# Half rows of the adjacency cast by their own loads in the edge and attention stages of a four-layer graph network on one core

**Profiler page.** The page is one execution under the profiler, slowest core; times in us unless marked ns, Lnnn a source line. Parts: engine busy times, 40 slices in busy tenths (PEclk is TensorE's granted clock), DMA queues, the critical chain, the costliest instruction groups (busy, mean ns, idle before and its releaser), DMA issues.

```text
span 1324.0 us, 35106 instructions
## 1 busy us (share of the span) xinstructions
PE 1139.3 (86%) x15054; PEld 937.7 (71%) x15054; DVE 937.4 (71%) x2037; ACT 784.3 (59%) x1001; POOL 228.1 (17%) x296
## 2 busy tenths in 40 slices
PE   4519898888866989999978999999999997778997
PEld 3418898888865766666656888888888654446886
DVE  5786677767995299999986998769995365553541
ACT  3479988778825123333327999989989365653000
POOL 5631011111103012222222000001220141220000
PEclk9759899999995889999989999999999998999999
DMA  9936567879518334433337345318852000020532
GB/s 217 179 52 68 63 73 115 117 108 133 71 3 293 101 100 124 116 114 111 106 111 223 106 143 197 114 59 294 286 186 104 5 29 17 16 96 1 189 118 87
DMA packets 128083, 153.77 MB, mean 116 GB/s; under 512 B 32065, under 2 KB 105393, under 8 KB 127665
## 3 DMA queue, kind: packets, MB, share of 16 engines
q1 hardware_dynamic: 74993, 127.05, 30.4%
q0 software_dynamic: 51744, 23.88, 15.8%
q10 hardware_dynamic: 1184, 0.53, 0.1%
HBM read 171.26 MB, written 35.60 MB: 156 GB/s over the span
## 4 chain that ended last, share of the span: by engine, by line
PE 54%; DVE 23%; issue 8%; ACT 6%; POOL 4%; DMA 3%; SPq 0%; DVEq 0%; POOLq 0%; ACTq 0%
PE PS L1620 18%; PE PS L1761 10%; PE PS L1762 9%; DVE scratch L1317 9%; PE PS L1815 8%; PE PS L1711 3%; POOL arena L704 2%; PE PS L1802 2%; DVE arena L1299 2%; DVE arena L1091 2%; PE PS L1718 1%; DVE arena L1343 1%; PE PS L1655 1%; DMA arena<-e_rows 1%; DMA arena<-in_edge_WhhT 1%
## 5 line engine op out<-in xcount | busy, mean ns | idle before, releaser
L1761 PE MATMUL PS<-arena 128*128 128x257 f16 x1452 | 325.3, 272 | 7.0 <-ACT arena L898 4.1
L1762 PE MATMUL PS<-arena 128*128 128x257 f16 x1452 | 325.3, 274 | 0.0
L1620 PE MATMUL PS<-arena 128*128 128x65 f16 x7744 | 260.1, 196 | 74.7 <-DVE arena L1137 40.4
L1620 PEld LDWEIGHTS PS<-arena 128*128 128x128 fp8e4 x7744 | 256.7, 99 | 78.0 <-issue 77.4
L812 ACT ACTIVATE arena<-arena 128x1408 fp8e4<-128x1408 f32 x176 | 241.9, 1456 | 45.9 <-DVE arena L1131 45.7
L1317 DVE CUSTOM_DVE_ANT_0 scratch<-arena 128x1408 bf16<-128x1408 bf16 x132 | 223.1, 1690 | 23.2 <-DMA arena<-e_rows 10.8
L898 ACT ACTIVATE arena<-arena 128x896 int16<-128x896 uint8 (+1 forms) x198 | 187.0, 971 | 22.1 <-DVE arena L1372 14.2
L1761 PEld LDWEIGHTS PS<-arena 128*128 128x128 bf16 x1452 | 142.7, 98 | 31.0 <-issue 8.2
L1762 PEld LDWEIGHTS PS<-arena 128*128 128x128 bf16 x1452 | 139.9, 96 | 21.5
L1131 DVE TENSOR_TENSOR arena<-arena,AT 128x352 int32<-128x352 int32 x176 | 91.2, 518 | 78.0 <-PE PS L1620 59.7
L889 ACT ACTIVATE arena<-arena,E1B 128x896 uint8<-128x896 f32 (+1 forms) x131 | 139.1, 1063 | 1.7 <-DMA arena<-m_rows 1.7
(11 more groups left out here) (189 smaller groups left out, 1338.3 us busy)
## 6 DMA issues: line engine op xcount, KB each, us to landing
arena<-adj_rows_half SPq DMA_DIRECT2D x88, 352.0 KB, 3.0
arena<-in_adj SPq DMA_DIRECT2D x44, 704.0 KB, 4.4
adj_rows_half<-in_adj POOLq DMA_DIRECT2D x22, 704.0 KB, 11.9
hw_saved<-arena SPq DMA_DIRECT2D x22, 387.0 KB, 4.2
AT<-in_adjT POOLq DMA_DIRECT2D x44, 176.0 KB, 8.3
arena<-hw_saved SPq DMA_DIRECT2D x9, 774.0 KB, 6.6
arena<-el_rows SPq DMA_DIRECT2D x8, 704.0 KB, 10.3
arena<-h_saved SPq DMA_DIRECT2D x44, 128.0 KB, 2.1
```

The lines of the kernel that those rows point to most:

```text
L1620: ins = pe.matmul(PS[:, first_bank(n) + i, (2 * r + q) * C0:(2 * r + q + 1) * C0], MASK[:, (m + j) % NMASK, q, k * P:(k + 1) * P], MOV[:, ...
L1761: pe.matmul(PS[:, k, 0:D + 1], weights, w[:, 0:D + 1], start=(j == 0), stop=False)
L1762: ins = pe.matmul(PS[:, k, 0:D + 1], weights, w[:, D + 2:2 * D + 3], start=False, stop=(j == NT - 1))
```

**Old kernel.**

| what | value |
|---|---|
| median of 3 runs | 1333.68 us (1328.94 to 1334.64) |
| the profiled execution | 1326.06 us, its span 1324.0 us |
| PE busy over the span | 1139.3 us (86%) |
| DVE busy | 937.4 us (71%) |
| ACT busy | 784.3 us (59%) |
| POOL busy | 228.1 us (17%) |
| chain that ended last | PE 54%, DVE 23%, issue 8%, ACT 6%, POOL 4%, DMA 3% |
| DMA queue of GpSimd (software) | 23.88 MB, 15.8% of 16 engines' span |
| DMA queue of SyncE (hardware) | 127.05 MB, 30.4% of 16 engines' span |

**Task.**

```python
def _gat_head(h, node_adj, edge_adj, W, a):          # layer 1, three heads
    hW = h @ W
    hp = (node_adj > 0) @ hW;  hm = (node_adj < 0) @ hW
    e_plus = leaky_relu(concat([hp, hm]) @ a)
    ...
    att = where(edge_adj > 0, e_plus[None, :], NEG_INF)
    att = softmax(att, axis=1)                        # needs the largest score among each row's neighbours
    return att * edge_adj @ hW

# layer 1: diagonal taken out of adj in both adjacencies
node_support = node_adj_norm @ h
edge_output = _gru_cell(node_support, h, ...)
edge_support = mean of three _gat_head(...)
node_output = _gru_cell(edge_support, h, ...)
x = x + de[:, None] * edge_output + dn[:, None] * node_output

# the four layers, each on h = relu(layernorm(x)); x is 2708 x 256, adj 2708 x 2708 of zeros and ones
# layer 0: attention with 4 heads, layer 1: above, layer 2: mean over neighbours and a linear, layer 3: a distance weight
```

**Change tried.** The DRAM copy and the DMA that zeroes its diagonal are gone. GpSimd issues a load for each half row straight from the 32-bit adjacency, cast to bf16 by the load, into one of three buffers; the diagonal block is masked in the buffer by DVE before head 0's and before head 2's maximum. The first support product, which stood after `e_mm`, is done block by block beside the turning, and the second one takes its place behind `e_mm`. Six of layer 0's thresholds are taken by ACT among the last copies of its operand `MOV`.

```diff
+    THR_AT = 14
+        ROW_BUFFERS = [AROW[:, 0, :], AROW[:, 1, :], MB0[:, 0:QUARTER // 2].bitcast(BF16)]
+        ROW_LAST = EB[:, 1, 0:QUARTER // 2].bitcast(BF16)
-        NOTI = sb("NOTI", [P, P])
+        NOTI = sb("NOTI", [P, P], BF16)
+        def row_slot(L):
+            return L % 3 if L < 2 * NT else (L - 2 * NT) % 3
+        def row_buffer(L):
+            return ROW_LAST if row_slot(L) == 2 and L >= 2 * NT else ROW_BUFFERS[row_slot(L)]
+        def maxima_needed(L):
+            if L < 2 * NT:
+                return maxima_after(L - 3) if L >= 3 else 0
+            return PAIRED if L == 2 * NT + 2 else maxima_after(L - 2 if L < 2 * NT + 2 else L - 3)
+        def row_loaded(L):
+            return sem(f"arow{row_slot(L)}"), 16 * sum(row_slot(i) == row_slot(L) for i in range(L + 1))
...
         # SyncE
-            sp.wait_ge(sem("rows_h"), 16 * NT)
-            sp.dma_start(AH_D..., ZB..., allow_slow_non_contiguous=True).then_inc(sem("rows_z"), 16)
-            def load_row(L):
-                sp.dma_start(AROW[:, L % 2, :], AH_D[t, :, c * QUARTER:(c + 1) * QUARTER]
-                             ).then_inc(sem(f"arow{L % 2}"), 16)
...
         # GpSimd
-            for t in range(NT):
-                pool.wait_ge(sem("masks_built"), 68 + 4 * t)
-                pool.dma_start(AH_D[t]..., t_in["adj"][t * P:(t + 1) * P, :]...).then_inc(sem("rows_h"), 16)
+            def load_row(L):
+                t, c = half_of(L)
+                if L >= 3:
+                    pool.wait_ge(sem("rmax"), maxima_needed(L))
+                pool.dma_start(row_buffer(L), t_in["adj"][t * P:(t + 1) * P, c * QUARTER:(c + 1) * QUARTER]
+                               ).then_inc(row_loaded(L)[0], 16)
+            for L in range(3):
+                load_row(L)
+            fetched = 3
             for t in range(NT + 1):
+                while t < NT and 2 * fetched < rows_before(t + 1):
+                    load_row(fetched); fetched += 1
                 if t < NT:
                     delta(t, 0, HR, GT)
+                while fetched < 2 * NT + 3 and maxima_needed(fetched) <= min(rows_before(t + 1) + 1, rows_before(t + 2)):
+                    load_row(fetched); fetched += 1
                 if t >= 1:
                     apply(t - 1, 0, HR)
+                while fetched < 2 * NT + 3 and maxima_needed(fetched) <= min(rows_before(t + 1) + 2, rows_before(t + 2)):
+                    load_row(fetched); fetched += 1
             for m in range(len(units1) * NT):
+                if m in row_at and row_at[m] + 3 < 4 * NT:
+                    load_row(row_at[m] + 3)
...
         # ScalarE
             for t in range(NT):
                 ...
+                if THR_AT <= t < THR_AT + NTHR:
+                    threshold(0, t - THR_AT)
...
         # VectorE, row_max
-                dve.wait_ge(sem(f"arow{L % 2}"), 16 * (L // 2 + 1))
+                dve.wait_ge(*row_loaded(L))
+                if h != 1 and c == diagonal_half(t):
+                    at = t * P - c * QUARTER
+                    block = row_buffer(L)[:, at:at + P].bitcast(mybir.dt.int32)
+                    link(dve.tensor_tensor(block, block, NOTI[:].bitcast(mybir.dt.int32), ALU.bitwise_and))
...
         # TensorE
             l1_transposes(0)
+            pe.wait_ge(sem("diag0"), DIAG0)
             for t in range(NT):
                 ...
+                support(0, 0, t, t + 1)
+                support(0, 1, t, t + 1)
             pe.wait_ge(sem("up"), 1)
-            pe.wait_ge(sem("diag0"), DIAG0)
...
-            support(0, 0, 0, 11)
+            support(1, 0, 0, 11)
...
-            support(0, 0, 11, NT)
+            support(1, 0, 11, NT)
...
-            support(0, 1, 0, 14)
+            support(1, 1, 0, 14)
...
-            support(0, 1, 14, NT)
+            support(1, 1, 14, NT)
...
             for t in range(NT):
                 s, c = divmod(t, 2)
-                if s + 1 < len(SUP):
+                if 2 <= s + 1 < len(SUP):
                     support(s + 1, c)
```

More of the change, by code:

```diff
@@ L158, in gnn_stack_kernel @@
         RD = a0.take(11)
-        ZB = a0.take(NT, dt=BF16, size=2)
         NOTB = a0.take(P, dt=FP8, size=1)
@@ L168, in gnn_stack_kernel @@
         HTF = AT[:, :, htf_at:htf_at + 4 * H0 * C0].bitcast(F32)
-        assert NREAL <= (P - 1) * NT
         THRi = THR.bitcast(mybir.dt.int32)
@@ L283, in gnn_stack_kernel @@
         MN_D = nc.dram_tensor("m_rows", [H1, NT, P], F32, kind="Internal").ap()
-        AH_D = nc.dram_tensor("adj_rows_half", [NT, P, N], BF16, kind="Internal").ap()
         HT_D = nc.dram_tensor("h_turned", [P, NT, 4 * P], F16, kind="Internal").ap()
@@ L355, in rows_before @@
             return min(PAIRED, -(-PAIRED * t // ROWS_LAST))
-        def loads_before(t):
-            return max(2, -(-rows_before(t) // 2))
         check_before = [2, 1, 1]
@@ L481, in _ @@
             load_bias(BIAS, BRB, "edge_bih", "edge_bhh", "be")
-            def load_row(L):
-                t, c = half_of(L)
-                if L >= 2:
-                    sp.wait_ge(sem("rmax"), maxima_after(L - 2))
-                sp.dma_start(AROW[:, L % 2, :], AH_D[t, :, c * QUARTER:(c + 1) * QUARTER]
-                             ).then_inc(sem(f"arow{L % 2}"), 16)
             def load_scores(to, h):
@@ L498, in _ @@
                     load_halves(GWS, 0, "we")
-            for L in range(2):
-                load_row(L)
             sp.wait_ge(sem("hts_act"), NT // 2)
@@ L540, in _ @@
                     load_h(t + 2, HR, 0)
-                for L in range(loads_before(t + 1) if t else 2, loads_before(t + 2)):
-                    load_row(L)
                 if t == NT - 2:
@@ L556, in _ @@
                         load_products(0, c)
-            for L in range(2 * NT, 2 * NT + 2):
-                load_row(L)
             for i in range(2):
@@ L573, in _ @@
                 h, g = units1[n]
-                if m in row_at and row_at[m] + 2 < 4 * NT:
-                    load_row(row_at[m] + 2)
                 if m + 6 in check_at:
@@ L654, in _ @@
             pool.memset(ALR, 0.0).then_inc(sem("consts"), 1)
-            link(pool.memset(ZB, 0.0))
             pool.memset(ET[:], 1.0).then_inc(sem("consts"), 1)
@@ L686, in _ @@
                 pool.dma_start(AT[:, t, GA[0][1] * P:NT * P], adjT[t, :, GA[0][1] * P:NT * P]).then_inc(sem("adj_b"), 16)
-            for t in range(NT):
-                pool.wait_ge(sem("masks_built"), 68 + 4 * t)
-                pool.dma_start(AH_D[t].rearrange("p (c n) -> c p n", c=8),
-                               t_in["adj"][t * P:(t + 1) * P, :].rearrange("p (c n) -> c p n", c=8)).then_inc(sem("rows_h"), 16)
             pool.wait_ge(sem("dn"), 16)
@@ L712, in _ @@
             for t in range(NT + 1):
+                while t < NT and 2 * fetched < rows_before(t + 1):
+                    load_row(fetched)
+                    fetched += 1
                 if t < NT:
                     delta(t, 0, HR, GT)
+                while fetched < 2 * NT + 3 and maxima_needed(fetched) <= min(rows_before(t + 1) + 1, rows_before(t + 2)):
+                    load_row(fetched)
+                    fetched += 1
                 if t >= 1:
                     apply(t - 1, 0, HR)
+                while fetched < 2 * NT + 3 and maxima_needed(fetched) <= min(rows_before(t + 1) + 2, rows_before(t + 2)):
+                    load_row(fetched)
+                    fetched += 1
             pool.wait_ge(sem("hw_mm"), NT)
             for m in range(len(units1) * NT):
+                if m in row_at and row_at[m] + 3 < 4 * NT:
+                    load_row(row_at[m] + 3)
                 if m in piece_at:
@@ L799, in _ @@
             act.wait_ge(sem("coef"), 1)
[L800 to L804, removed]
             def threshold(n, j):
@@ L813, in threshold @@
                                bias=ERB[:, j, h:h + 1], scale=SHARP, saturate=False).then_inc(sem("t_act"), 1)
-            act.wait_ge(sem("mov"), NT)
-            act.wait_ge(sem("u_mm"), 1)
+            for t in range(NT):
+                act.wait_ge(sem("t_b"), t + 1)
+                act.wait_ge(sem("t_d"), t + 1)
+                act.activation(MOV[:, t, :, 0, :], TS[:, t % 3, :].rearrange("p (h c) -> p h c", c=C0), ACT.Copy
+                               ).then_inc(sem("mov_hi"), 1)
+                if t == THR_AT:
+                    act.wait_ge(sem("u_mm"), 1)
+                    act.wait_ge(sem("elb0"), 16)
+                if THR_AT <= t < THR_AT + NTHR:
+                    threshold(0, t - THR_AT)
             for n, (g, h) in enumerate(units0):
@@ L819, in _ @@
                 for j in range(NT):
-                    threshold(n, j)
+                    if n > 0 or j >= NTHR:
+                        threshold(n, j)
             norm_sqrt(1, 0)
@@ L839, in _ @@
                     act.activation(HTS[:, u, :], PS[:, 6 + u % 2, 0:D].bitcast(F16), ACT.Copy).then_inc(sem("hts_act"), 1)
-            act.wait_ge(sem("fr_arg"), 1)
```

(40 more changed lines are left out.)

**Estimate beforehand.** The prediction took DVE to bound the edge stage, with PE waiting for it. Its terms, -3 + 2 + 5 + 1 + 6 = +11 us, gave 1345 us, 8 times in 10 between 1326 and 1366 us.

**Outcome.** Change in run time: -1.1%.

| | before | after |
|---|---|---|
| median of 4 runs each, same chip | 1331.31 us (1325.03 to 1334.64) | 1315.26 us (1312.32 to 1317.27) |
| the profiled execution, its span | 1326.06 us, 1324.0 us | 1317.27 us, 1313.8 us |

The ratio of after to before is 0.9893, with a 95% interval of 0.9855 to 0.9931: the kernel became faster by 1.1%, some 14 us by that ratio; the two medians of the table are 16.1 us apart and the two profiled executions 8.8 us. 1345 us had been predicted.

A forecast was written before the change was run, and what follows sets the result against it.

The forecast's parts named there:

- The copies: Beside layer 0's masks, on no engine's path: removing them frees DMA time and shortens nothing.
- at its own pace: Layer 0: PE, once started, was said to run at a pace of its own.
- Early thresholds: Start of layer 0: six thresholds of about 1.4 us leave it but hold up the copies of MOV; -3 us.
- The support product beside the turning: Four matmuls stretch each step of nearly full PE; denser work lifts the clock, shortening the piece behind the scores; +2 us.
- nothing back in the edge stage: First two edge steps: taking the support product out gives 0 us, because PE idles there for DVE.
- The diagonal masks: On DVE: 22 in the edge stage at 0.25 us, +5 us; 22 in the attention mostly hidden behind PE, +1 us.
- The cast loads: Edge stage: landing in 8.3 to 11.9 us and issued late, they make DVE wait in part of the steps; +6 us.
- GpSimd's list: Many loads are issued only after GpSimd's share of the gates, two or three maxima before use, about 5 us.

**Why the prediction was wrong.**

**The copies were taken to cost nothing, and that step failed.** The prediction said that 22 casting DMA copies of the adjacency to DRAM, written beside layer 0's mask products, were on no engine's path, so that taking them out "frees DMA time and shortens nothing". They were worth 25 to 34 us, by the mask products alone or by the medians. With the copies alone put back into the changed kernel, and nobody reading them, it took 1348.87 us instead of 1315.26, and the mask products 288.5 us instead of 263.2. This is the main cause of the measured outcome: the change is faster because the copies are gone, and in spite of what replaced them. That no engine waits for the copies was read rightly; what was overlooked stood in the trace of the kernel before, 32.9 us in which PE waited for nothing that the profile shows, so that PE did not run "at its own pace" there.

**How they cost it.** PE in layer 0 does 128 matmuls of 65 columns in 4.2 us, and with their weight loads these are 256 instructions, one block of its instruction queue (120 packets of 16.4 KB for PE's 30108 instructions). So it uses up a block every 4.2 us. With the copies the DMA engines were busy to 0.84 and PE stood idle for 25.0 of 150 us, "issue" with no releaser, in gaps that lie at multiples of 128 matmuls; without them 1.8 us at a DMA share of 0.10. Each such gap among the mask products, 24 before and 10 after, ends 1.2 to 1.6 us after a packet of the instruction queue landed, so PE was waiting for its next block. A packet's own time was the same in both kernels (0.95 and 0.96 us); with the copies it started late, up to 9.3 us after the one before it. Over the whole stage after 125 us the gaps fell from 32.9 to 8.6 us. The clock went with them: before, the granted clock was 0.97 in those 150 us and a group of 128 matmuls took 5.66 us behind a gap of 4.96 us, where 4.22 us is usual; after, it was 1.00. PE's busy time for the same mask products fell by 8.1 us (260.1 to 252.0). The two together, 24.3 and 8.1 us, are 32.4 us; against them stand 2.2 us more of gaps before 125 us, and the stage became 30.9 us shorter. The copies put back alone gave 25.3 us of this; of the other 5.6 us some 3 are what runs with one and the same layer 0 differ by, and the rest stays open.

Two more runs bear it out. Nine such copies beside matmuls of 256 columns, where a block lasts about 14 us, made no gap at all at a DMA share of 0.81. And copies by SyncE's hardware queue without a cast brought more than a third of the gaps back (16.6 us, against 8.6 without copies and 29.6 with GpSimd's), so it is not a matter of GpSimd's queue alone. What in the traffic makes a packet start late, the busy share of the DMA engines or the number of packets, was not separated. ACT and DVE showed no issue gap in that stage and waited for PE or for each other; they and the other engines have few instructions, 4998 of the trace's 35106 against PE's 30108.

**Early thresholds, predicted -3 us: wrong, 0.** They were put ahead of the copies of the operand MOV to shorten the start, and PE's first mask product came at 93.6 us instead of 93.0, within the 91.2 to 95.7 us at which runs with the same code for the start began. A threshold of 1.45 us between two copies of 0.65 us made a step of 1.88 us out of one of 1.37, and a table load of 1.28 us came on top, so the copies ended later by about what the thresholds saved. With them undone the kernel took the same 1315.26 us.

**The support product beside the turning (PE's transposes at the start of layer 1), predicted +2 us and nothing back in the edge stage: right in the sum, not in the parts.** The clock did rise in the turning, as expected (granted 0.81 against 0.56), and the turning itself took 36.2 us against 35.3. "Nearly full" PE was not there before: it was busy for 16.2 of the 21 us from 400 to 421. The piece behind the scores shrank, as expected, from 4.7 to 3.9 us in the chain. But the edge scores took 19.5 us instead of 15.4, with 6.2 us of gaps of the same "issue" kind against 2.3; these too end 1.2 to 1.5 us after a packet of the instruction queue landed. They lie where the half rows' first loads now go through the DMA engines, and some of them stay (3.6 us) with the product back at its old place; how much is due to those loads no run separates. That nothing comes back in the edge stage is borne out: with the product back at its old place that stretch took 285.0 us, within the 283.7 to 285.3 us of runs that leave it alone. Undone alone, the move changed nothing in the time: 1315.70 us.

**The diagonal masks, predicted +5 and +1 us: right.** The row says 247 ns each, 5.2 us in the edge stage; leaving all 44 out took 5.2 us from the edge stretch and 1.4 us from the attention, and 8.2 us from the median.

**The cast loads, predicted +6 us by DVE waiting for them: right in kind, too small.** They landed in 4.5 us, faster than the 8.3 to 11.9 us that the prediction read from the copies and loads of layer 0, and still DVE waited 9.8 us in the edge stage, at five places, where before it did not wait for a half row there at all. DVE's waits there, the second line being those of the masks:
```profile
DVE scratch L1339 <- DMA arena<-in_adj: 6.6, 3, 3.2
DVE arena L1338 <- DMA arena<-in_adj: 3.2, 2, 1.6
```
What the prediction said of GpSimd's list holds: it asks for the next loads only behind its subtraction for the gates. All five waits ended 4.2 to 4.5 us after the end of such a subtraction, about the time of one landing. So the late issue brought the waits and not a slow landing. The chain of waits of the changed kernel, 446 to 456 us:
```profile
447.21 1.47 POOL arena L705
448.68 4.19 DMA arena<-in_adj
452.87 0.02 issue
452.89 1.63 DVE scratch L1339
```
L705 is that subtraction, and the load starts at its end, though its buffer had been free since the second maximum ended at 438.8 us. The masks' 5.2 and the waits' 9.8 us come to 15.0 us, beside the 15.6 us by which the edge stage, from the second row maximum (the one that waits for head 1's scores) to the attention's first product, grew from 243.6 to 259.2 us.

So the later stages' loss was forecast at 14 us and was 20, and layer 0's gain was forecast at 3 us and was 31: had the copies been priced at the 25 us or more that they cost, the sum would have come out on the right side.

**What to carry to other kernels.**

A DMA that no engine waits for need not be free. Where an engine runs unrolled short instructions, its blocks of instructions come by DMA as well, and other traffic can make them late; look for "issue" gaps at even distances in its timeline, count the instructions between them, and compare them with the landings of the instruction queue's packets and the DMA share of that window before calling background traffic harmless. If such a copy is needed, put it beside long instructions: here nine of the copies beside 256-column matmuls left PE's work unbroken (though the kernel's median rose by 4.5 to 5.0 us that its profile does not place), while 22 beside 65-column ones cost 25 us of gaps and clock in the trace. When loads move to another engine's list, ask what stands ahead of them in that list: the three-buffer ring waited for its issue, not for its landing.

**What the runs showed of the hardware.**

- PE's idle "issue" gaps lie at multiples of 128 matmuls with their weight loads, 256 instructions, and they came to 1.8 us in 150 us at a DMA share of 0.10 and to 25.0 us at 0.84.
- Each of these gaps, 24 before and 10 after, ends 1.2 to 1.6 us after a packet of 16.4 KB landed on the instruction queue q8. The packets took about 0.95 us each with and without the copies, but with them started up to 9.3 us apart, where PE uses up a block in 4.2 us.
- Bytes alone do not set the delay: uncast copies through SyncE's queue (180 GB/s moved in all, share 0.53, 21724 packets) went with 9.7 us of gaps in those 150 us, casting copies through GpSimd's (118 GB/s, share 0.84, 47182 packets) with 24.1 us.
- Matmuls of 256 columns, a block in about 14 us, ran without a gap at a DMA share of 0.81.
- A casting load of 128 rows of 1408 words landed in 4.5 us; the 22 casting copies from DRAM to DRAM, twice the data in 8 pieces a row, took 11.9 us each.
